# Attention prologue of a cross-attention and expert kernel: batch 1's key projection, its context split and two weight casts in other places

**Profiler page.** How to read it: one execution, slowest core, us unless ns; L and a number is a source line. 1 busy time by engine, 2 the same in 40 slices (tenths; PEclk the granted TensorE clock), 3 DMA queues, 4 the chain that set the end, 5 groups by cost and what they waited for, 6 DMA issues and landing times.

```text
span 273.6 us, 6021 instructions
## 1 busy us (share of the span) xinstructions
PE 261.3 (95%) x2078; PEld 252.0 (92%) x2078; DVE 212.0 (77%) x510; ACT 170.0 (62%) x338; POOL 96.8 (35%) x126
## 2 busy tenths in 40 slices
PE   8869999999699999899999999999999999999996
PEld 8868999999499989899999999999999999998895
DVE  1796989887678879989696886949789596835875
ACT  4786778787575457285774849659386774806400
POOL 1484594493547658000032040411405023052100
PEclk9999999999999999999999999999999999999999
DMA  6990699020042221705629084490925714010464
GB/s 202 330 327 3 184 334 333 4 91 12 13 144 77 80 76 56 230 24 189 190 71 340 2 253 163 115 312 2 294 111 179 245 38 162 2 34 16 137 199 153
DMA packets 27094, 39.20 MB, mean 143 GB/s; under 512 B 6671, under 2 KB 20774, under 8 KB 27072
## 3 DMA queue, kind: packets, MB, share of 16 engines
q1 hardware_dynamic: 24592, 34.71, 39.4%
q0 software_dynamic: 1920, 3.86, 4.1%
q10 hardware_dynamic: 560, 0.34, 0.4%
HBM read 29.26 MB, written 10.52 MB: 145 GB/s over the span
## 4 chain that ended last, share of the span: by engine, by line
PE 84%; DVE 8%; ACT 3%; issue 2%; DMA 2%; POOL 1%; SPq 0%; DVEq 0%
PE bank L906 72%; DVE h_lo L1364 2%; PE bank L929 2%; PE bank L1262 2%; PE bank L993 2%; PE bank L1248 2%; DMA raw<-in_attw 2%; PE bank L1006 1%; POOL sw_lo L514 1%; PE bank L1301 1%; DVE h_hi L1568 1%; DVE o L1480 1%; DVE qf_lo L1400 1%; PE bank L1044 1%; DVE xt_lo L1364 1%
## 5 line engine op out<-in xcount | busy, mean ns | idle before, releaser
L598 POOL DMA_INDIRECT ybuf<-yw,to_row x24 | 27.1, 1130 | 71.9 <-ACT yw L849 67.0
L1364 DVE TENSOR_TENSOR ew_lo<-raw,ew_hi 128x1024 fp32r<-128x1024 f32 (+1 forms) x40 | 44.6, 1117 | 0.5
L1364 DVE TENSOR_TENSOR h_lo<-h_all,h_hi 128x320 fp32r<-128x320 f32 (+1 forms) x80 | 41.5, 518 | 2.7
L1568 DVE CAST h_hi<-h_all 128x320 fp32r<-128x320 f32 (+1 forms) x80 | 25.8, 322 | 22.4 <-ACT h_all L732 22.0
L906 PE MATMUL bank<-h_hi,ew_hi 128*128 128x320 f32 x128 | 40.7, 318 | 0.0
L906 PE MATMUL bank<-xe_hi,ew_hi 128*128 128x320 f32 x128 | 39.8, 311 | 0.0
L906 PE MATMUL bank<-xe_hi,ew_lo 128*128 128x320 f32 x128 | 39.6, 309 | 0.0
L906 PE MATMUL bank<-h_lo,ew_hi 128*128 128x320 f32 x128 | 39.6, 309 | 0.0
L906 PE MATMUL bank<-h_hi,ew_lo 128*128 128x320 f32 x128 | 39.6, 309 | 0.0
L906 PE MATMUL bank<-xe_lo,ew_hi 128*128 128x320 f32 x128 | 39.6, 309 | 0.0
L732 ACT ACTIVATE h_all<-bank,bexp 128x320 f32<-128x320 f32 x64 | 31.9, 530 | 9.1 <-PE bank L906 5.0
(11 more groups left out here) (226 smaller groups left out, 741.8 us busy)
## 6 DMA issues: line engine op xcount, KB each, us to landing
raw<-in_wch SPq DMA_DIRECT2D x36, 512.0 KB, 5.6
xbuf<-pre SPq DMA_DIRECT2D x1, 2580.0 KB, 12.4
ybuf<-pre SPq DMA_DIRECT2D x1, 2048.0 KB, 17.6
yk<-ybuf SPq DMA_DIRECT2D x4, 512.0 KB, 5.9
xg<-xbuf SPq DMA_DIRECT2D x8, 224.0 KB, 4.1
raw_ad<-in_adw SPq DMA_DIRECT2D x9, 160.0 KB, 2.2
ctx_raw<-in_ctx SPq DMA_DIRECT2D x4, 256.0 KB, 6.7
raw<-in_attw SPq DMA_DIRECT2D x4, 256.0 KB, 5.3
```

Of the source, the lines that this page charges most:

```text
L598: g.indirect_dma_start(out=ybuf, out_offset=bass.IndirectOffsetOnAxis(ap=idx, axis=0), in_=yw[par][0:n, j, :], in_offset=None, bounds_chec ...
L1364: return v.tensor_tensor(dst, src, hi, ALU.subtract)
L1568: v.tensor_copy(h_hi[:, m, 0:n], src[:, 0:n]).then_inc(h_hi_done, 1)
```

**Old kernel.**

| what | value |
|---|---|
| executions | 275.43, 277.28 and 278.45 us, median 277.28 us |
| the profiled execution | 275.59 us, its span in the trace 273.6 us |
| busy in the span | PE 95%, PEld 92%, DVE 77%, ACT 62%, POOL 35% |
| granted TensorE clock | 1.0 in all 40 slices |
| chain that ended last | PE 84%, DVE 8%, ACT 3% |
| PE busy, 0 to 14.7 us | 12.87 us |
| PE busy, 14.7 to 16.83 us | 0.02 us |
| PE busy, 16.83 to 26.1 us | 9.19 us |
| PE busy, 26.1 to 26.55 us | 0.03 us |
| PE busy, 26.55 to 66 us | 39.32 us |
| PE busy, 66 to 75 us | 6.42 us |

**Task.**

```python
n = layernorm(x)
q, k, v = heads(n @ Wq.T + bq), heads(ctx @ Wk.T + bk), heads(ctx @ Wv.T + bv)
q_prime = relu(einsum('bhnd,fd->bhnf', q, Wqf))
k_prime = relu(einsum('bhnd,fd->bhnf', k, Wkf)) * mask[:, None, :, None]
kv = einsum('bhnf,bhne->bhfe', k_prime, v)
out = einsum('bhmf,bhfe->bhme', q_prime, kv) / (einsum('bhmf,bhf->bhm', q_prime, k_prime.sum(2))[..., None] + 1e-8)
x = x + merge_heads(out) @ Wo.T + bo
x = x + moe(layernorm(x))    # 8 experts, top 2, capacity 160 for each choice, adapters, and 0.2 * a shared expert
```

**Patch.** TensorE projects the keys of batch 1 right behind the queries of batch 0, and no longer behind the key-value turn of batch 0. For that ScalarE takes the high part of batch 1's context right behind the values of batch 0, and GpSimd takes its low part ahead of the low part of batch 0's values. The high part of the query weights is made by VectorE. ScalarE's high parts of the output weights and of the gate move behind the first chunk of the shared weights. The high and low parts of batch 1's keys are made ahead of batch 1's turned input. From batch 1's values on every group takes the next bank.

```diff
@@ -81,8 +81,8 @@
 def attention_groups():
 
     first = [("kf", 0, j) for j in range(4)]
-    order = [("k", 0, 0), ("v", 0, 0), ("tx", 0, 0)] + first + [("q", 0, 0)]
-    drained = order[:]
+    order = [("k", 0, 0), ("v", 0, 0), ("tx", 0, 0)] + first + [("q", 0, 0), ("k", 1, 0)]
+    drained = order[:-1]
     for b in range(B):
         last = b == B - 1
         kf, qf, to, kv, tkv, qkv = ([(stage, c, j) for j in range(n)] for stage, c, n in (
@@ -98,9 +98,12 @@
             drained += kf + qf + to + tkv + tb + t2 + wo + [("tlg", 0, 0), ("pos", 0, 0)]
         else:
             tx, k, v, q = ([(stage, b + 1, 0)] for stage in ("tx", "k", "v", "q"))
+            early = k if b == 0 else []
+            k = [] if b == 0 else k
             order += kf + qkv + qf + kv + tx + to + v + tkv + tb + k + q + t2 + wo
-            drained += kf + qf + to + tx + v + tkv + tb + k + q + t2 + wo
-    bank = [n % 8 for n in range(len(order) - 1)] + [5]
+            drained += kf + qf + early + to + tx + v + tkv + tb + k + q + t2 + wo
+    turn = order.index(("v", 1, 0))
+    bank = [(n + (n >= turn)) % 8 for n in range(len(order) - 2)] + [3, 4]
 
     seam = [("to", B - 1, 0), ("to", B - 1, 1), ("tb", B - 1, 0), ("t2", B - 2, 0), ("wo", B - 1, 0), ("lg", 1, 0),
             ("tlg", 1, 0), ("pos", 1, 0), ("t2", B - 1, 0), ("lg", 2, 0), ("tlg", 2, 0), ("pos", 2, 0)]
@@ -350,7 +353,7 @@
 
         def wait_bank(eng, bank):
 
-            wait_finished(eng, [ORDER[n] for n in range(LAST_ATT) if BANK[n] == bank][-1])
+            wait_finished(eng, [ORDER[n] for n in range(len(ORDER)) if BANK[n] == bank][-1])
 
         block = stack.enter_context(nc.Block())
 
@@ -513,12 +516,17 @@
             def low_half(dst, src, hi):
                 return g.tensor_tensor(dst[:, :], src[:, :], hi[:, :], ALU.subtract)
 
+            def context_low(b):
+                eng.wait_ge(ctx_high, b + 1)
+                g.tensor_tensor(ct_lo[:, :, :], ctx_raw[:, :, S * b:S * b + S], ct_hi[:, :, :], ALU.subtract).then_inc(ctx_split, 1)
+
             for t in (kvt_hi, kvt_lo):
                 g.memset(t[:, :, :].bitcast(F32), 0.0).then_inc(kvt_zeroed, 1)
             eng.wait_ge(pool_const, 2)
             ln1_apply(0)
             eng.wait_ge(const_ready, 1)
             mask_columns(0)
+            context_low(1)
             values_low(0)
             eng.wait_ge(rows_ld, 16)
             g.tensor_scalar(brow[:, 2, :], brow[:, 2, :], 0.2, None, ALU.mult).then_inc(sb2_scaled, 1)
@@ -526,10 +534,6 @@
             eng.wait_ge(misc_ld, 32)
             for k in range(META):
                 g.tensor_copy(rows[:, :, D + k].bitcast(I32), dest[:, 0:NT]).then_inc(meta_ids, 1)
-
-            def context_low(b):
-                eng.wait_ge(ctx_high, b + 1)
-                g.tensor_tensor(ct_lo[:, :, :], ctx_raw[:, :, S * b:S * b + S], ct_hi[:, :, :], ALU.subtract).then_inc(ctx_split, 1)
 
             def add_bo(b):
                 eng.wait_ge(ln1_out, TT * b + TT)
@@ -562,7 +566,8 @@
 
             for b in range(B):
                 if b + 1 < B:
-                    context_low(b + 1)
+                    if b:
+                        context_low(b + 1)
                     ln1_apply(b + 1)
                 add_bo(b)
                 if b > 1:
@@ -678,7 +683,7 @@
             def context_hi(b):
                 eng.wait_ge(ctx_in[b], 16)
                 if b:
-                    full("k", b - 1)
+                    full("k" if b > 2 else "v", b - 1)
                 a.activation(ct_hi[:, :, :], ctx_raw[:, :, S * b:S * b + S], ACT.Copy).then_inc(ctx_high, 1)
 
             queries = lambda j: qf_hi[:, j::4, :]
@@ -695,13 +700,10 @@
             ln1_sqrt(0)
             biased_hi("k", k_hi, BK, 0)
             turned_hi("tx", nt_hi, 0)
-            chunk_hi(WQ)
             values_hi(0)
+            context_hi(1)
             features_hi("kf", keys, 0, range(4))
             biased_hi("q", q_hi, BQ, 0)
-            chunk_hi(WO)
-            eng.wait_ge(misc_ld, 32)
-            a.activation(gate_hi[:, :, :], gate_raw[:, :, :], ACT.Copy).then_inc(gate_hi_done, 1)
 
             def key_values_copy(b, j):
                 full("kv", b, j)
@@ -740,7 +742,7 @@
                 last = b == B - 1
                 if b:
                     features_hi("kf", keys, b, range(4))
-                if not last:
+                if b and not last:
                     context_hi(b + 1)
                 if b >= 2:
                     ln_sqrt(mv2, sd2, ln2_mv, ln2_sd, b - 2)
@@ -750,6 +752,8 @@
                     ln1_sqrt(b + 1)
                 features_hi("qf", queries, b, range(4))
                 key_values_copy(b, 0)
+                if b == 0:
+                    biased_hi("k", k_hi, BK, 1)
                 if not last:
                     turned_hi("tx", nt_hi, b + 1)
                 key_values_copy(b, 1)
@@ -762,8 +766,6 @@
                     for i in range(2):
                         dst, src = kv_blocks(kvt_hi, b, j, i)
                         hi_done(a.activation(dst, src, ACT.Copy))
-                if b == 0:
-                    biased_hi("k", k_hi, BK, b + 1)
                 if not last:
                     values_hi(b + 1)
                 if b:
@@ -777,6 +779,10 @@
                 if last:
                     break
                 shared_weights_hi(b)
+                if b == 0:
+                    chunk_hi(WO)
+                    eng.wait_ge(misc_ld, 32)
+                    a.activation(gate_hi[:, :, :], gate_raw[:, :, :], ACT.Copy).then_inc(gate_hi_done, 1)
                 if b == 1:
                     eng.wait_ge(ad_ld, 16)
                     a.activation(sdn_hi[:, :, :, :], down_copies(), ACT.Copy).then_inc(ad_hi, 1)
@@ -1087,6 +1093,7 @@
             turn_queries(0)
             key_features(0)
             project_queries(0)
+            project_keys(1)
 
             def logits(n):
 
@@ -1137,7 +1144,8 @@
                 turn_key_values(b)
                 if b:
                     turn_back(b - 1)
-                project_keys(b + 1)
+                if b:
+                    project_keys(b + 1)
                 project_queries(b + 1)
                 if b >= 2:
                     turn_normed(b - 2)
@@ -1502,6 +1510,8 @@
             biased_low("k", k_lo, k_hi, BK, 0)
             eng.wait_ge(brow_ld, 16)
             values(0)
+            eng.wait_ge(aw_ld[WQ], 16)
+            v.tensor_copy(aw_part(aw_hi, WQ), raw_aw(WQ)).then_inc(aw_hi_done, 1)
             turned_low("tx", nt_lo, nt_hi, 0)
             chunk_low(WQ)
             for j in range(4):
@@ -1521,12 +1531,15 @@
                     queries_low(b, j)
                 if b:
                     divide(b - 1)
+                else:
+                    biased_low("k", k_lo, k_hi, BK, 1)
                 turned_low("tx", nt_lo, nt_hi, b + 1)
                 values(b + 1)
                 key_values_low(b)
                 if b:
                     turned_low("tb", o_lo, o_hi, b - 1)
-                biased_low("k", k_lo, k_hi, BK, b + 1)
+                if b:
+                    biased_low("k", k_lo, k_hi, BK, b + 1)
                 biased_low("q", q_lo, q_hi, BQ, b + 1)
                 if b >= 2:
                     normed_low(b - 2)
```

**Forecast.** TensorE was taken to set the pace save for two holes; filling them gives 1.49 + 0.5 = 2.0 us, part given back, leaving about 1.2 us: 277.28 - 1.2 = 276.1 us, range 274.6 to 277.7 us.

**Outcome.** Change in run time: -0.54%.

| | before | changed |
|---|---|---|
| median, 20 executions each | 277.28 us | 276.15 us |
| lowest to highest | 275.43 to 278.51 us | 274.75 to 277.65 us |
| the profiled execution, its span | 275.59 us, 273.6 us | 274.88 us, 272.7 us |
| ratio, 95% interval | | 0.9946 [0.9929, 0.9963] |

The changed kernel is faster by 0.5% (0.4 to 0.7%). Its time falls into three groups by the mean clock that TensorE was granted: 9 executions with 1.0 (0.999 in two of them) take 274.8 us, 6 with 0.993 or 0.994 take 276.4 us, and 5 with 0.988 take 277.2 us. The times before fall into like groups: 3 around 275.5, 14 around 277.3 and 3 around 278.5 us. Group against group the gain is 0.65, 0.90 and 1.26 us; both profiled executions have a clock of 1.0, and their spans differ by 0.9 us.

What follows compares the result with a forecast made beforehand.

Steps and rivals of the forecast that it cites:

- The two holes: TensorE, batch 0's query features and batch 1's key features: projection 1.49 us plus wait 0.5 us, together 2.0 us gained.
- The context in time: Batch 1's context: high part from ScalarE at about 12.9 us, GpSimd's low part ready at 14.2 us, needed at about 14.7.
- The rest shifts with it: Behind batch 1's query features: the rest of the kernel is TensorE's and shifts with the gain; no size of its own.
- What is given back: Batch 1's query features need the banks of its first two key features; that path starts 0.5 to 1.3 us sooner, not 2.0.
- about 1.2 us: Whole kernel: the gain expected after part of the 2.0 us is given back, 277.28 to 276.1 us.
- Why it is given back: VectorE's low key features come behind the output weights, whose high part (0.63 us) ScalarE makes only behind the shared chunk.
- The way to a slower kernel: Batch 0's low values end at 17.53 us or later, delaying products at 17.7 us; with the bank wait, 278.2 us.

**Why the prediction was right, and where its steps were off.**

The prediction gave 276.1 us (274.6 to 277.7 us); the median is 276.15 us, 1.13 us under the 277.28 us of before. The main cause of the gain is the one it named: batch 1's key projection left TensorE's full stretch and went into a hole ahead of batch 0's query features. With that projection put back, together with its copies and the order of the banks, and the rest of the change kept, the median was 278.27 us, where the kernel before had 277.26 us in the same session, and both old waits of TensorE (2.1 and 0.5 us) were there again.

- **The two holes.** It added 1.49 us of projection and 0.5 us of wait to 2.0 us by the start of batch 1's key features. That came true. They started 2.08 us sooner (24.44 against 26.52 us); the wait for the low queries fell from 2.11 to 0.67 us, and that for the low keys vanished.
- **The context in time.** It had the low part ready at 14.2 us, thanks to the query weights' cast leaving ScalarE. It was ready at 14.20 us. With that cast back on ScalarE the query features of batch 0 came 0.53 us later and those of batch 1 0.54 us. At an equal clock the kernel lost only 0.29 us by it, for the reason given under "The rest shifts with it".
- **What is given back.** It expected batch 1's query features to wait for the banks of the first two key features, and that path to start 0.5 to 1.3 us sooner. It started 0.90 us sooner (28.93 against 29.83 us), the wait was 1.27 us, and TensorE kept 0.90 us, the middle of that range. The step that missed is the next one: the prediction went from 0.5 to 1.3 us on this path to a gain of "about 1.2 us" and gave no reason for the difference. That term was too large by 0.3 us.
- **Why it is given back.** It laid this to the output weights' high part, which ScalarE makes late. That was the smaller share: with it early again only 0.30 us came back. The path was already late ahead of it: the low queries, which VectorE makes first, started 1.21 us sooner than before (25.89 against 27.10 us), 0.87 us less than the key features, since ScalarE makes their high part only behind that of the values. Behind them VectorE had its low part of the output weights and two small jobs to do, before the change as after it. With these three also moved ahead of the low queries, 1.32 us came back, the bank wait was gone, and the median was 274.84 us; at a clock of 1.0 that is 2.16 us under the kernel before. So the side jobs between the low queries and the low key features were the larger share, in the sense that moving them takes the whole wait away.
- **The rest shifts with it.** The 0.90 us at 30 us is 0.93 us at 70 us and 0.9 us at the end of the span. But the time of an execution is more than its span: what it has beside the span grew by 0.2 us (from about 1.96 to 2.16 us in the mean), so that at a clock of 1.0 only 0.65 us of time are left. With the query weights' cast back on ScalarE that rest was 1.96 us again. The prediction had no term for it, and its cause stays open.
- **The way to a slower kernel.** It feared that batch 0's low values, moved from 16.24 to 17.5 us, would hold up the products at 17.7 us. They ended at 17.42 us, the products started at 17.67 us, and no wait showed.
- **The closeness of the median.** Within the groups of equal clock the change is worth 0.65, 0.90 and 1.26 us, and in the traces 0.9 us. That the median fell by 1.13 us, so near to the forecast of 1.2 us, is in part luck, for the mixture of the groups did it: 9 of its 20 executions ran with a clock of 1.0, where only 3 of the 20 of before lie in the lowest group. Over all sessions it is 14 of 30 against 16 of 74. Whether the change itself makes the clock drop rarer was not isolated.
- **The banks.** The prediction did not speak of the step of one in the banks. It is needed: with the banks in plain turn batch 1's values wait 1.11 us for the low part of batch 1's keys, and the median was 277.85 us, the time of the kernel before.

**What to carry to other kernels.**

Work that is moved into a hole of the busiest engine is worth what that engine's next wait leaves of it: look for the next buffer or bank that it will ask for, and for all that stands in front of the instruction that frees it, on every engine of that path. Small jobs that are needed much later (here three of VectorE, 1.4 to 2.2 us together in a list of fixed order) belong into idle time, not between two steps of the path that frees a bank. A group moved ahead in a rotation of banks shifts who shares a bank with whom, so follow the turn for a round behind it. And where the times of a kernel fall into groups by the granted clock, compare group with group: a median over all mixes the gain with the number of executions in each group.

**What the runs showed of the hardware.**

TensorE's granted clock falls behind the hole at the end of the attention, in some executions and not in others, at the same schedule. These are stretches of the changed kernel in an execution whose clock stays at 1.0, and then of the kernel in which ScalarE makes the high parts of the output weights and the gate early again, in an execution with the drop; the columns are the length, PE busy, granted clock, DMA share and GB/s:

```profile
68.00:70.00 2.00, 1.06 (x13) 1.00 0.01 4
70.00:72.00 2.00, 0.87 (x8) 1.00 0.00 0
72.00:74.00 2.00, 1.49 (x7) 1.00 0.03 12
74.00:76.00 2.00, 2.00 (x19) 1.00 0.83 250
```

```profile
68.00:70.00 2.00, 1.07 (x13) 1.00 0.01 4
70.00:72.00 2.00, 0.79 (x8) 0.78 0.00 0
72.00:74.00 2.00, 1.57 (x4) 0.50 0.13 16
74.00:76.00 2.00, 2.00 (x8) 0.50 0.72 246
76.00:78.00 2.00, 2.00 (x13) 0.51 0.00 0
78.00:80.00 2.00, 2.00 (x19) 1.00 0.03 8
```

TensorE is busy for 1.9 of the 4 us from 68 to 72 us in both, with waits of 0.94 and then 1.64 us up to 72.5 us; in one the clock stays at 2.4 GHz, in the other it is at 1.2 GHz up to 78 us. The changed kernel profiled a second time shows the drop as well, at a mean clock of 0.65 from 72 to 74 us and 0.50 from 74 to 76 us. In the changed kernel the executions with a mean clock below 0.999 take 1.5 or 2.4 us more, which is more than the whole gain. The Trainium skill says in "TensorE: Matmul & The Clock Gate", Part 1, What's actually happening, that the clock has two states, 1.2 and 2.4 GHz; the stretches at 0.50 and 1.00 agree.

VectorE's side jobs took very different times in different places. While GpSimd subtracted to make `v_lo` (27.16 to 28.85 us, in the kernel with the high parts early), the cast to `tri_ones` took 0.79 us and `gate_lo` 0.71 us, and `gate_lo` ended at 28.94 us, 0.09 us behind GpSimd. In the changed kernel `gate_lo` came just behind `v_lo` and took 0.21 us. GpSimd was slowed too: `v_lo` took 1.55 to 1.80 us beside these jobs, and 1.34 us where they had been moved ahead and VectorE made the low key features beside it. These, which read a PSUM bank, took 2.47 or 2.48 us in either place. One experiment takes the other engine's job away: beside VectorE's cast of the query weights (0.42 us) a small fill of GpSimd took 0.62 us, and 0.34 us with that cast back on ScalarE.

The Trainium skill says in "SBUF — State Buffer", SBUF: two separate sides, that VectorE and GpSimd share a pair of ports which the one that starts first holds for its whole instruction while the other is blocked; for VectorE it names instructions in a 2-port mode, and those with two SBUF inputs against a GpSimd instruction that reads SBUF. The ends at 28.85 and 28.94 us agree with that. A block for the whole instruction is not what the kernel with the side jobs moved ahead shows: there `tri_ones` took 0.29 us and `gate_lo` 0.42 us, both inside a multiplication of GpSimd that ran from 25.16 to 26.34 us (1.18 us, where it takes 0.92 us elsewhere), so there both engines lost some time and neither stood still to the other's end.
